# Attention steps of three slots, keys ordered by fours and triangular diagonal slots in an eight-core layer

**Trace summary.** The page is one execution under the profiler, slowest core; times in us unless marked ns, Lnnn a source line. Parts: engine busy times, 40 slices in busy tenths (PEclk is TensorE's granted clock), DMA queues, the critical chain, the costliest instruction groups (busy, mean ns, idle before and its releaser), DMA issues.

```text
span 2535.6 us, 57362 instructions; the slowest of 8 cores (2524.0 to 2535.6 us)
## 1 busy us (share of the span) xinstructions
PE 2373.5 (94%) x20232; PEld 1401.2 (55%) x20232; DVE 1212.9 (48%) x2456; ACT 1328.0 (52%) x2177; POOL 146.2 (6%) x160
## 2 busy tenths in 40 slices
PE   4599999889999999999999999999989999998786
PEld 2256644346666666666666666666644444444342
DVE  0011135576666666666666666666601221112455
ACT  0022225448888787878888888887720000004554
POOL 1000025510000000000000000000001110000000
PEclk8799999989999999999999999999999999999998
DMA  9998892010000000000000000000046666553023
GB/s 153 165 150 131 131 144 44 3 18 2 2 2 2 2 2 2 2 2 2 2 2 2 2 2 2 2 2 2 2 91 130 127 143 138 110 118 61 34 100 133
DMA packets 31515, 137.30 MB, mean 54 GB/s; under 512 B 3472, under 2 KB 7952, under 8 KB 21264
## 3 DMA queue, kind: packets, MB, share of 16 engines
q0 software_dynamic: 17168, 99.76, 23.6%
q1 hardware_dynamic: 14080, 33.88, 3.8%
HBM read 216.59 MB, written 16.78 MB: 92 GB/s over the span
## 4 chain that ended last, share of the span: by engine, by line
PE 91%; DMA 3%; ACT 2%; DVE 2%; another core or an unknown queue 1%; issue 1%; POOLq 0%; POOL 0%; ACTq 0%; DVEq 0%
PE psE L695 17%; PE s L572 12%; PE pv L590 10%; PE s L543 10%; PE s L559 8%; PE psK L464 5%; PE psO L477 5%; PE wk L509 5%; PE psC L639 5%; PE s L569 3%; PE psY L763 3%; PE s L542 2%; PE wk L500 2%; PE psZ L737 2%; DMA x<-x_r 2%
## 5 line engine op out<-in xcount | busy, mean ns | idle before, releaser
L1073 DVE TENSOR_REDUCE pm<-s 128x1 f32<-128x512 f32 x1152 | 761.4, 687 | 363.7 <-PE s L543 353.8
L902 ACT ACTIVATE P<-s,consts 128x512 bf16<-128x512 f32 x1152 | 729.8, 685 | 121.9 <-PE s L572 109.4
L695 PE MATMUL psE<-wo,Q 128*128 128x512 bf16 x2048 | 444.2, 380 | 6.7 <-DMA wo<-wo_r 5.8
L590 PE MATMUL pv<-Vx,P 128*128 128x129 bf16 x4608 | 449.6, 220 | 0.0
L543 PE MATMUL s<-K,Q 128*128 128x512 bf16 x1152 | 438.9, 382 | 6.0 <-DVE pm L1073 5.7
L572 PE MATMUL s<-Q,K 128*128 128x128 bf16 x4608 | 377.6, 220 | 0.0
L590 PEld LDWEIGHTS pv<-Vx,P 128*128 128x128 bf16 x4608 | 329.4, 97 | 77.4 <-issue 0.3
L572 PEld LDWEIGHTS s<-Q,K 128*128 128x128 bf16 x4608 | 280.6, 98 | 133.1 <-issue 103.0
L695 PEld LDWEIGHTS psE<-wo,Q 128*128 128x128 bf16 x2048 | 200.7, 98 | 249.9 <-issue 9.8
L559 PE MATMUL s<-mrow,wsh 2*128 2x512 bf16 x1152 | 235.3, 384 | 0.3 <-ACT P L902 0.2
L908 ACT ACTIVATE mv<-mv,consts 128x1 f32<-128x1 f32 x8 | 2.3, 284 | 442.2 <-DVE mv L1115 442.2
(11 more groups left out here) (120 smaller groups left out, 1837.5 us busy)
## 6 DMA issues: line engine op xcount, KB each, us to landing
x<-x_r POOLq DMA_DIRECT2D x32, 1024.0 KB, 24.3
wo<-wo_r POOLq DMA_DIRECT2D x32, 1024.0 KB, 8.8
xres<-x_own SPq DMA_DIRECT2D x16, 1024.0 KB, 10.3
out<-x SPq DMA_DIRECT2D x32, 512.0 KB, 3.0
wqa<-wqa_r POOLq DMA_DIRECT2D x4, 2048.0 KB, 80.7
wqb<-wqb_r POOLq DMA_DIRECT2D x4, 2048.0 KB, 25.5
A<-A_r POOLq DMA_DIRECT2D x32, 128.0 KB, 9.0
B<-B_r POOLq DMA_DIRECT2D x4, 1024.0 KB, 17.8
```

The costliest lines, as they stand in the source:

```text
L590: mm = pe.matmul(out, v["P"][n % RING][:, b * 128:(b + 1) * 128], v["Vx"][h % 2][:, kb * VSTRIDE:kb * VSTRIDE + 129], start=(kb == 0), sto ...
L695: mm = pe.matmul(p[f"psE{t}"][:], v["Q"][:, h * 1024 + t * 128:h * 1024 + t * 128 + 128], v["wo"][k % 3][:, j * 512:(j + 1) * 512], start= ...
L902: act.activation(v["P"][n % RING], v["p"][f"s2_{n % 3}"][:], AF.Exp, scale=v["scale"]).then_inc(s["ex"], 1)
L1073: dve.reduce_max(pm[:, t * 8 + g:t * 8 + g + 1], v["p"][f"s1_{n % 2}"][:], axis=AX).then_inc(s["mx"], 1)
```

**Starting point.**

| what | us |
|---|---|
| median of 3 runs | 2533.09 |
| the three runs | 2531.77, 2536.11, 2533.09 |
| span of the profiled execution (slowest core) | 2535.6 |
| spans of the 8 cores | 2524.0 to 2535.6 |
| PE busy, of the span | 2373.5 (94%) |
| DVE busy, ACT busy, POOL busy | 1212.9, 1328.0, 146.2 |
| in 318 us of attention (960 to 1278): PE, ACT, DVE busy | 318.00, 258.05, 214.42 |

**Computes.**

```python
q = rmsnorm(x @ wq_a.T) @ wq_b.T                 # 32 heads of 64 + 64 (rope)
ckv, k_pe = split(x @ wkv_a.T)                   # 256 + 64
k_nope, v = split(rmsnorm(ckv) @ wkv_b.T)        # 32 heads of 64 and 128
scores = einsum("bqhd,bkhd->bhqk", q_full, k_full) * softmax_scale
attn = softmax(where(causal, scores, min))
x = layernorm(x + einsum("bhqk,bkhd->bqhd", attn, v) @ wo.T)
x = layernorm(x + ffn(x))                        # router, top 16 of 64 experts of rank 8
```

**Change tried.**

- Keys: position 4j+c of each four comes first, then the three others, so in a diagonal slot key block b (128 keys) belongs to the queries from 32b on. The own rows are read from x with a stride of four columns.
- Diagonal slots of the second pass: score matmul b writes only columns 32b to 128 of its block, and the mask covers the four 32x32-column triangles alone, in two matmuls. GpSimd clears the part of the weights that belongs to no query.
- TensorE and ScalarE go in steps of three slots. The shift uses row groups by `n % 3`. The places of the units change, and the evictions of "m" and "a" units go from ScalarE to VectorE.
- The exponential's scale is an immediate.

```diff
 def key_order(core):
-    own = np.arange(S).reshape(8, 512) % 4 == core % 4
-    rows = np.arange(S).reshape(8, 512)
-    return np.concatenate([np.concatenate([r[o], r[~o]]) for r, o in zip(rows, own)])
+    c = core % 4
+    return np.arange(S).reshape(1024, 4)[:, [c] + [i for i in range(4) if i != c]].reshape(S)
...
-UNIT_AT = {2: "m1", 4: "k", 7: "a1", 9: "v", 11: "m0", 13: "v", 15: "k", 17: "a0", 19: "v", 21: "k",
-           23: "v", 25: "v", 27: "k", 29: "v", 31: "v", 33: "v"}
+UNIT_AT = {1: "k", 3: "m1", 4: "k", 7: "v", 9: "a1", 10: "v", 13: "k", 15: "m0", 16: "v", 19: "v",
+           21: "a0", 22: "v", 25: "k", 28: "v", 31: "v", 34: "v"}
+STEP = 3
+TAIL = 12
... (pool_program)
+    for h in range(H):
+        for t in range(NT):
+            n = h * NS + LAST[t]
+            w = v["P"][n % RING]
+            pool.wait_ge(s["ex"], n + 1)
+            pool.memset(w[:, 128:160], 0.0)
+            pool.memset(w[:, 256:512].rearrange("p (b w) -> p b w", w=128)[:, :, 0:64], 0.0)
+            pool.memset(w[:, 448:480], 0.0).then_inc(s["clear"], 1)
... (pe_own)
-                               v["x"][g % 2][:, kc * 512:kc * 512 + 128],
+                own = v["x"][g % 2][:, kc * 512:(kc + 1) * 512:4]
... (pe_shift)
-    r = n % 4 * 32
+    r = n % STEP * 32
... (pe_scores)
     if g == t:
-        pe.matmul(v["p"][f"s2_{n % 3}"][:], v["idn16"], v["amask_t"], start=False, stop=False)
+        pe.matmul(bank[:, 0:480].rearrange("p (b w) -> p b w", w=160)[:, :, 0:32], v["idn16"],
+                  v["amask_t"][:, 0:96], start=False, stop=False)
+        pe.matmul(bank[:, 480:512], v["idn16"], v["amask_t"][:, 96:128], start=False, stop=False)
     for b in range(4):
         kb = 4 * g + b
+        o = 32 * b if g == t else 0
+        mm = pe.matmul(bank[:, b * 128 + o:(b + 1) * 128], v["K"][h % 6][:, kb * 128:(kb + 1) * 128],
+                       v["Q"][:, h * 1024 + t * 128 + o:h * 1024 + t * 128 + 128], start=False, stop=(b == 3))
... (pe_weighted)
-    pe.wait_ge(s["ex"], n + 1)
     if g == t:
+        pe.wait_ge(s["clear"], h * NT + t + 1)
         pe.wait_ge(s["v_ev"], 8 * h + t + 1)
+    else:
+        pe.wait_ge(s["ex"], n + 1)
... (pe_program)
-        for i in range(0, NS if h < H else 10, 2):
-            for j in (i, i + 1):
-                if h < H:
+        for i in range(0, NS if h < H else TAIL, STEP):
+            if h < H:
+                for j in range(i, i + STEP):
                     pe_shift(pe, v, s, h, j)
-            for j in (i, i + 1):
-                if h < H:
-                    pe_scores(pe, v, s, h, j)
-            for j in (i, i + 1):
+                pe_scores(pe, v, s, h, i)
+            if h + 1 < H:
+                pe_maxima(pe, v, s, h + 1, i)
+            if h < H:
+                pe_scores(pe, v, s, h, i + 1)
+                pe_scores(pe, v, s, h, i + 2)
+            for j in range(i, i + STEP):
+                if h + 1 < H and j > i:
+                    pe_maxima(pe, v, s, h + 1, j)
                 if 0 <= h * NS + j - LAG < H * NS:
                     pe_weighted(pe, v, s, h * NS + j - LAG)
-                if h + 1 < H:
-                    pe_maxima(pe, v, s, h + 1, j)
                 for unit in WORK.get((h, j), []):
                     pe_work(pe, v, s, unit)
... (act_work: the branches for "m" and "a" are gone; dve_program calls this after the maxima of slot i)
+def dve_turned(dve, v, s, unit):
+    kind, n, _ = unit
+    wk = v["p"]["wk"][:].bitcast(BF16)[:, 0:512]
+    if kind == "m":
+        q = n % 2
+        dve.wait_ge(s["mr_mm"], n + 1)
+        dve.tensor_copy(v["mrow"][:, q * 512:(q + 1) * 512], wk).then_inc(s["mr_ev"], 1)
+    else:
+        dve.wait_ge(s["at_mm"], n + 1)
+        dve.tensor_copy(v["Q"][:, n * 512:(n + 1) * 512], wk).then_inc(s["at_ev"], 1)
```

More of the change, by code:

```diff
@@ L149, in prepare_inputs @@
         amask = np.where(ok, 0.0, -3.0e38).astype(BF)
-        amask_t = C(np.transpose(amask.T.reshape(4, 128, 128), (1, 0, 2))).reshape(128, 512)
+        blocks = amask.T.reshape(4, 128, 128)
+        amask_t = C(np.concatenate([blocks[b][:, 32 * b:32 * b + 32] for b in range(4)], axis=1))
         m = dict(shared)
@@ L196, in layout @@
     v["amask"] = m("amask", 0, 1 * KB)
-    v["amask_t"] = m("amask_t", 1 * KB, 1 * KB)
+    v["amask_t"] = m("amask_t", 1 * KB, 256)
     v["cos_o"] = m("cos_o_sb", 176 * KB, 2 * KB)
@@ L284 @@
 q_mm q_pe q_cp q_a q_rope q_rot q_ready
-kinit_d kinit_k kinit_p k_mm k_ev v_mm v_ev s1 mx m_red m_hi m_lo mr_mm mr_ev s2 ex nm pv fin_rcp fin at_mm at_ev
+kinit_d kinit_k kinit_p k_mm k_ev v_mm v_ev s1 mx m_red m_hi m_lo mr_mm mr_ev s2 ex clear nm pv fin_rcp fin at_mm at_ev
 e_mm e_ev e_st e_ag e_mv e_ln e_rstd e_nb n1
@@ L476, in pe_own @@
             for hh in range(2):
-                mm = pe.matmul(v["p"]["psO"][:, hh * 512:(hh + 1) * 512],
-                               v["x"][g % 2][:, kc * 512:kc * 512 + 128],
+                own = v["x"][g % 2][:, kc * 512:(kc + 1) * 512:4]
+                mm = pe.matmul(v["p"]["psO"][:, hh * 512:(hh + 1) * 512], own,
                                v["wqa"][:, kc * 1024 + hh * 512:kc * 1024 + hh * 512 + 512],
@@ L567, in pe_scores @@
     n = h * NS + i
+    bank = v["p"][f"s2_{n % 3}"]
     if g == t:
-        pe.matmul(v["p"][f"s2_{n % 3}"][:], v["idn16"], v["amask_t"], start=False, stop=False)
+        pe.matmul(bank[:, 0:480].rearrange("p (b w) -> p b w", w=160)[:, :, 0:32], v["idn16"],
+                  v["amask_t"][:, 0:96], start=False, stop=False)
+        pe.matmul(bank[:, 480:512], v["idn16"], v["amask_t"][:, 96:128], start=False, stop=False)
     for b in range(4):
         kb = 4 * g + b
-        mm = pe.matmul(v["p"][f"s2_{n % 3}"][:, b * 128:(b + 1) * 128],
-                       v["K"][h % 6][:, kb * 128:(kb + 1) * 128],
-                       v["Q"][:, h * 1024 + t * 128:h * 1024 + t * 128 + 128], start=False, stop=(b == 3))
+        o = 32 * b if g == t else 0
+        mm = pe.matmul(bank[:, b * 128 + o:(b + 1) * 128], v["K"][h % 6][:, kb * 128:(kb + 1) * 128],
+                       v["Q"][:, h * 1024 + t * 128 + o:h * 1024 + t * 128 + 128], start=False, stop=(b == 3))
     mm.then_inc(s["s2"], 1)
@@ L793, in act_program @@
         for unit in WORK.get((-1, 32 + t), []):
-            act_work(act, v, s, unit)
+            if unit[0] in "kv":
+                act_work(act, v, s, unit)
     for h in range(H + 1):
-        for i in range(0, NS if h < H else 10, 2):
-            for j in (i, i + 1):
+        for i in range(0, NS if h < H else TAIL, STEP):
+            for j in range(i, i + STEP):
                 if h < H:
                     act_weights(act, v, s, h, j)
-            for j in (i, i + 1):
+            for j in range(i, i + STEP):
                 for unit in WORK.get((h, j), []):
-                    act_work(act, v, s, unit)
+                    if unit[0] in "kv":
+                        act_work(act, v, s, unit)
     stage_end(act, s, 2)
@@ L886, in act_work @@
                  wk[:].rearrange("p (k w) -> p k w", w=128)).then_inc(s["v_ev"], 1)
[L887 to L893, removed]
 def act_weights(act, v, s, h, i):
@@ L901, in act_weights @@
     act.wait_ge(s["s2"], n + 1)
-    act.activation(v["P"][n % RING], v["p"][f"s2_{n % 3}"][:], AF.Exp, scale=v["scale"]).then_inc(s["ex"], 1)
+    act.activation(v["P"][n % RING], v["p"][f"s2_{n % 3}"][:], AF.Exp,
+                   scale=SOFTMAX_SCALE).then_inc(s["ex"], 1)
 def act_norm1(act, v, s, t):
@@ L1010, in dve_program @@
         dve_maxima(dve, v, s, 0, u)
+        if u == LAST[3] + 1:
+            dve_turned(dve, v, s, ("m", 0, None))
     for h in range(H + 1):
-        for i in range(NS if h < H else 10):
+        for i in range(NS if h < H else TAIL):
             if h + 1 < H:
                 dve_maxima(dve, v, s, h + 1, i)
+            for unit in WORK.get((h, i), []):
+                if unit[0] in "ma":
+                    dve_turned(dve, v, s, unit)
             for back, t in FIN_AT[i]:
@@ L1183 @@
           ("sin_k", (128, 2048), F32), ("cos_o", (128, 1024), F32), ("sin_o", (128, 1024), F32),
-          ("amask", (128, 512), BF16), ("amask_t", (128, 512), BF16), ("ident16", (128, 128), BF16), ("rot", (64, 64), BF16),
+          ("amask", (128, 512), BF16), ("amask_t", (128, 128), BF16), ("ident16", (128, 128), BF16), ("rot", (64, 64), BF16),
           ("cvec", (128, 8), F32)]
```

**Forecast.** The prediction took TensorE to set the time in the attention stage; shifts 1.9 + triangles 1.3 - net waits 0.7 = 2.5 us a head, 80 us in all, gave 2,453 us, range 2,415 to 2,505.

**Effect.** The kernel now needs 2.9% less time.

The changed kernel stands at 0.9706 of the one before (95% interval 0.9638 to 0.9774): faster. The profiled execution took 2,465.89 us (another, 2,465.88), against 2,533.42 us, the median of five runs before: 67.5 us less, 13 us off the forecast. These two times by themselves give 0.973, inside the interval.

A forecast was written before the change was run, and what follows sets the result against it.

The forecast's parts named there:

- TensorE bounds the loop: Attention stage: TensorE is busy without a gap and sets the time, about 41.6 us a head, 32 heads about 1,330 us.
- Three shifts share one pass: TensorE, step starts: three shifts share the 0.32 us of two, paid 12 times a head, not 18: 1.9 us less.
- Triangles: TensorE, diagonal slots: shorter mask and score matmuls save 0.12 to 0.2 us, eight times: 1.0 to 1.6 us a head.
- VectorE's evictions: Units behind turned maxima and outputs on the same bank: four waits of about 0.35 us cost 1.4 us a head.
- The third shift waits for the last exponential: Step starts: ScalarE's three exponentials and a K eviction reach about 3.2 us in a 3.0 us step; a microsecond a head.
- Two thirds of these costs replace old waits: Attention loop: ScalarE's copies caused short waits before too, so the eviction and third-shift costs come to 0.7 us a head net.
- GpSimd's clearing of the unused weights: Diagonal slots: GpSimd's clearing has some 4 us before its result is needed.
- The strongest way to the other side: Attention steps: three shifts serialise, every step waits for its last exponential, 12 x 0.25 us a head; near 2,570 us.

**Why the prediction came out right, and which of its steps did not.**

The forecast was 2,453 us; the kernel took 2,466 us, 67.5 us less than before. The main cause: TensorE, which sets the time of the attention loop, lost about 4.2 us of work per head, of which waits for VectorE gave 2.2 us back. 2.5 us of the work were groups of shifts (the two-row matmuls that subtract the maximum, issued together at the start of each step of the stream), 12 a head instead of 18; 1.76 us were the shorter diagonal slots. The loop over 32 heads went from 1,323.3 to 1,256.0 us; outside it the profiled spans differ by 4 us.

- **TensorE bounds the loop.** Right. With whole diagonal slots put back alone the kernel took 2,520 us, and a head grew by 1.75 us, just what TensorE's longer slots add.
- **Three shifts share one pass.** The mechanism was right: three take 0.32 us from their start to the next matmul, as two did. The term was too small: 1.9 us a head was forecast, about 2.5 us it is, since 0.10 us passes ahead of each group as well (the first shift follows four weighted matmuls after 0.33 us, a full matmul after 0.23 us). With steps of two put back alone the kernel took about 2,500 us and not 2,545: shorter steps also cut the waits below by 1.4 us a head.
- **Triangles.** Right, and larger: 1.3 us a head was booked, 1.76 us it is. The sum took matmuls at a pitch of 0.057 us whatever their width; 96 columns take 0.042 us, 64 and 32 columns 0.028 us. "TensorE: Matmul & The Clock Gate" of the Trainium skill, section "Back-to-back issue gap", gives N/2.4 + 2.5 ns for isolated matmuls of N columns, with a floor near 25 ns up to 64, but about 81 ns for each matmul of 128 columns in a sustained stream of weight loads and matmuls. This stream is of that kind, and it goes by the first: 56, 42, 28 and 28 ns for 128, 96, 64 and 32 columns; the measurement decides against the 81 ns.
- **VectorE's evictions.** The mechanism was right: the next unit of work on the same PSUM bank as a turned unit (transposed maxima or outputs) waits for VectorE's copy. Three of the four waits are 0.39 us where 0.35 us was forecast; the fourth is 1.06 us, and the four cost 2.23 us a head instead of 1.4. With the following unit moved one slot away the kernel took 2,428 us, 38 us less. Whether the copies would have cost less on ScalarE was not tried.
- **The third shift waits for the last exponential, a further microsecond a head.** This did not come: in eight heads of the changed kernel only six shifts started over 0.1 us behind the one before, and the last exponential had ended about 2 us earlier. The forecast took 0.635 us for an exponential, and the immediate scale brought it to about 0.52 us; but that is not the reason, for with the scale read from its tile again a head took the same 39.52 us. The step is longer than the 3.0 us that the forecast gave it: 39.51 us in 12 steps are 3.29 us each, more than its own 3.2 us for three exponentials and an eviction.
- **Two thirds of these costs replace old waits, so 0.7 us net.** This is the step that failed. The kernel before had few such waits: in 318 us of its loop no group of its matmuls shows idle time ahead of it, and shifts that start late behind the one before them cost it 0.29 us a head, against 0.14 us now. So 0.15 us a head of old waits went, where about 1.7 us had been credited. Most of what its 41.7 us held beyond the matmuls' columns was the 0.10 us on either side of its 18 groups of shifts, 3.6 us a head. The net cost is 2.1 us.

The misses went both ways: gains of 4.2 us a head against the forecast's 3.2, net costs of 2.1 against 0.7. So the total, 2.2 us a head by the trace against 2.5, came out closer than its terms, and that it did is luck. GpSimd's clearing of the unused weights, for which the forecast saw some 4 us to spare, shows in no wait of TensorE in those eight heads. The strongest way to the other side, shifts one after another and a wait in every step, did not occur; by the forecast's own terms (3.0 us a head of waits, less 1.3 for the triangles) it would have ended near 2,590 us and not 2,570.

**What to carry to other kernels.**

Where one engine is saturated, book its time from start to start of its instructions; what the counted columns leave over is then seen as switching or as waiting, and is not credited against new waits by guess. When an eviction moves to another engine, count the slots between the producer and the next user of its buffer, with the work already queued on the new engine: one slot of distance was worth 38 us here.

**What the runs showed of the hardware.**

- Going from full matmuls to matmuls of two rows on a row group and back takes TensorE about 0.10 us more each way (0.153 us and not 0.056 behind a weighted matmul; 0.317 us and not 0.215 to the next full matmul); within a group three shifts start 0.003 us apart.
- Matmuls of 32 columns follow each other as those of 64 do, after 0.028 us, with a full 128-column weight load for each of them.
- A scale read from a tile instead of an immediate lengthens the 128x512 exponential from 597 to 687 ns. The Trainium skill, "ScalarE: Activation LUTs", section "What ACT_TABLE_LOAD costs", has about 93 ns for each such operand; these traces agree with 90 ns.
